# g rows stored whole per strip, last weight columns copied on chip, other homes for x and LoRA buffers, stored blocks in pairs

**Profiler page.** One profiled execution on the slowest core, in us unless ns is written; L12 is line 12 of the kernel. 1 busy time (PEld: TensorE's weight loads), 2 busy tenths in 40 slices (PEclk: granted clock), 3 DMA queues, 4 the chain that ended last, 5 costly groups with the idle time before them and its releaser, 6 DMA issues.

```text
span 2233.8 us, 26689 instructions
## 1 busy us (share of the span) xinstructions
PE 2072.4 (93%) x9488; PEld 1683.7 (75%) x9488; DVE 1649.6 (74%) x2478; ACT 808.1 (36%) x1163; POOL 46.3 (2%) x58
## 2 busy tenths in 40 slices
PE   3889998999899989979999999999988988998999
PEld 3767776777778767868878878878877776776787
DVE  8878877976897455476696696686678669777987
ACT  7634454555455323242242242242242223223221
POOL 4100000000000000000000000000000000000000
PEclk8999999999999999989999999999999999999999
DMA  9688888998888789943354555455466776776786
GB/s 265 222 230 218 215 256 205 266 273 225 253 243 251 235 232 240 256 123 121 128 167 166 172 188 168 157 204 170 140 217 213 269 257 221 260 243 243 248 279 222
DMA packets 403675, 483.62 MB, mean 217 GB/s; under 512 B 27976, under 2 KB 232968, under 8 KB 400344
## 3 DMA queue, kind: packets, MB, share of 16 engines
q1 hardware_dynamic: 400232, 470.88, 68.7%
q0 software_dynamic: 3312, 11.03, 1.5%
HBM read 303.15 MB, written 179.72 MB: 216 GB/s over the span
## 4 chain that ended last, share of the span: by engine, by line
PE 70%; DVE 11%; DMA 9%; SPq 4%; issue 4%; ACT 1%; DVEq 0%; ACTq 0%
PE ps L1702 21%; PE ps L1703 21%; PE ps L1704 21%; DMA xc_d<-rq 4%; SPq L534 3%; PE ps L1748 3%; PE ps L1717 2%; DMA rq<-xc_d 1%; PE ps L1775 1%; DVE xs L1394 1%; DVE temp L1528 1%; DMA temp<-acc_d 1%; DVE wb L1356 1%; DMA code_w<-in_L_ffn_codes_dram 1%; PE ps L1698 1%
## 5 line engine op out<-in xcount | busy, mean ns | idle before, releaser
L1702 PE MATMUL ps<-wb,xs 128*128 128x512 f32 x1568 | 620.5, 396 | 4.6 <-DVE e_sb L1419 2.5
L1703 PE MATMUL ps<-wb,xs 128*128 128x512 f32 x1568 | 618.6, 395 | 0.0
L1704 PE MATMUL ps<-wb,xs 128*128 128x512 f32 x1568 | 616.7, 393 | 0.0
L1702 PE MATMUL ps<-wq,tile 128*128 128x512 f32 x1088 | 473.9, 436 | 21.0 <-DVE tile L1231 21.0
L1704 PE MATMUL ps<-wq,tile 128*128 128x512 f32 x1088 | 431.3, 396 | 0.0
L1703 PE MATMUL ps<-wq,tile 128*128 128x512 f32 x1088 | 430.2, 395 | 0.0
L1702 PEld LDWEIGHTS ps<-wb,xs 128*128 128x128 f32 x1568 | 299.4, 191 | 65.3 <-issue 3.8
L1704 PEld LDWEIGHTS ps<-wb,xs 128*128 128x128 f32 x1568 | 298.7, 190 | 63.9
L1703 PEld LDWEIGHTS ps<-wb,xs 128*128 128x128 f32 x1568 | 298.9, 191 | 57.6
L1018 ACT CAST xs<-xr 128x512 fp32r<-128x512 f32 x224 | 139.2, 622 | 489.9 <-DVE xr L1370 168.3
L1702 PEld LDWEIGHTS ps<-wq,tile 128*128 128x128 f32 x1088 | 208.2, 191 | 91.7 <-issue 23.6
(11 more groups left out here) (117 smaller groups left out, 1906.8 us busy)
## 6 DMA issues: line engine op xcount, KB each, us to landing
raw<-in_L_cond_weight_dram SPq DMA_DIRECT2D x128, 512.0 KB, 6.4
x_raw<-xc_d SPq DMA_DIRECT2D x224, 256.0 KB, 3.5
o_sb<-acc_d SPq DMA_DIRECT2D x192, 256.0 KB, 4.3
xc_d<-rq SPq DMA_DIRECT2D x26, 1792.0 KB, 7.8
acc_d<-o_sb SPq DMA_DIRECT2D x128, 256.0 KB, 2.0
wc_d<-cs SPq DMA_DIRECT2D x62, 448.0 KB, 7.1
x_nat<-in_x_dram SPq DMA_DIRECT2D x104, 256.0 KB, 5.2
wr<-wc_d SPq DMA_DIRECT2D x24, 1024.0 KB, 6.5
```

The costliest lines, as they stand in the source:

```text
L1702: nc.tensor.matmul(out_ap, t_hi, m_hi, start=first, stop=False, skip_group_check=onto)
L1703: nc.tensor.matmul(out_ap, t_hi, m_lo, start=False, stop=False, skip_group_check=onto)
L1704: return nc.tensor.matmul(out_ap, t_lo, m_hi, start=False, stop=last, skip_group_check=onto)
```

**Timings so far.**

- median of 3 runs: 2236.76 us (2235.69 to 2241.15)
- profiled execution's own time: 2235.92 us
- its span: 2233.8 us
- busy: TensorE, VectorE, ScalarE: 2072.4 us (93%), 1649.6 us (74%), 808.1 us (36%)
- mean granted TensorE clock: 0.976 of full speed
- DMA share by stretch of 40 equal slices: about 0.9 in the first half, 0.4 to 0.8 in the second
- VectorE waiting for `temp` loads, 1650 to 2110 us: 30.8 us, 10 times

**Reference program.**

```python
low  = einsum('bsi,bri->bsr', x, lora_a[id])
h    = einsum('bsi,oi->bso', x, weight) + bias1 + scale[id] * einsum('bsr,bor->bso', low, lora_b[id])
w    = NF4[codes] * absmax_per_64
out  = x + einsum('bsd,od->bso', h, w) + bias2
```

**Change tried.** The g rows of a strip go whole into a new DRAM tensor `gs_d`, with one DMA for the hi and one for the lo part; three DMAs in DRAM spread them into `gi_d` later, at the start of the second phase. The last 128 columns of the first four weight blocks, which were stored and loaded again in a second part, are copied in SBUF by ScalarE, and the first phase's blocks are made whole and not in two parts. The first x blocks wait for less and two of them have other homes. Bias rows, `low_st` and `restk` have other homes, and the constant rows of `low_st` are set once. `temp` is two buffers of two blocks each, so that stored blocks are loaded and stored in pairs. On VectorE the LoRA additions stand one product earlier, and `sum_low` one or two.

```diff
-    TEMPS = 3
+    TEMPS = 2
-        x_raw = [... (176, 178, 180, 182, 184, 186, 196, 198)]
+        x_raw = [... (176, 178, 180, 182, 184, 186, 156, 158)]
-        low_st = [at(f"low_st{b}", 158 + b, [P, 2, P], F32R) for b in range(2)]
+        low_st0, low_st1 = at("low_st0", 205.25, [P, 2, P], F32R), at("low_st1", 204, [P, 6, P], F32R)
+        low_st = [low_st0[:, :, :], low_st1[:, 0:6:5, :]]
-        temp = [at(f"temp{i}", kb, [P, QW], F32) for i, kb in enumerate((192, 194, 156))]
+        temp = [at(f"temp{i}", 192 + 4 * i, [P, 2, QW], F32) for i in range(TEMPS)]
...
             def store_g(j):
-                for half, src, done, firsts in ((HI, g_hi, s_ghi, (0, 2 * R)), (LO, g_lo, s_glo, (R,))):
+                for half, src, done in ((HI, g_hi, s_ghi), (LO, g_lo, s_glo)):
                     sp.wait_ge(done, j + 1)
-                    for first in firsts:
-                        for t in range(NB):
-                            dst = gi_d[t, first:first + R, :].rearrange("r (u j e) -> r u j e", j=NS, e=P)[:, :, j, :]
-                            sp.dma_start(dst, src[t * R:(t + 1) * R, :]...).then_inc(s_gst, 16)
+                    dst = gs_d[half].rearrange("r (u t e) -> r u t e", t=NS, e=P)[:, :, j, :]
+                    sp.dma_start(dst, src[:, :]...).then_inc(s_gst, 16)
+            def gather_g():
+                sp.wait_ge(s_gst, 32 * NS)
+                for first, half in ((0, HI), (R, LO), (2 * R, HI)):
+                    sp.dma_start(gi_d[:, first:first + R, :], gs_d[half].rearrange("(t r) o -> t r o", r=R)
+                                 ).then_inc(s_gat, 16)
...
 # load_x of the first round
                 elif role == A12:
-                    sp.wait_ge(s_wst, 32 * HK * NS)
+                    sp.wait_ge(s_acc, JOBS)
+                elif role == A11:
+                    sp.wait_ge(s_tr, 4 * UNITS)
+                    sp.wait_ge(s_xst, 16 * 8)
+                else:
+                    sp.wait_ge(s_xst, 16 * UNITS)
...
 # end of the first half, SyncE
-                        sp.wait_ge(s_xst, 16 * UNITS)
...
+                        store_w_sums(j, 6)          # after the x loads of job 15
...
-                    load_w(0, HOMES[0][B11], 0, 0, END)
-                    load_w(0, HOMES[0][T3], 0, 1, END)
                     sp.wait_ge(s_wquarter, 1)
-                    load_w(0, HOMES[0][B21], 1, 0, PART)
-                    store_last_a11()
-                    sp.wait_ge(s_wst0, 32)
-                    load_w(0, HOMES[0][B22], 1, 1, END)
-                    load_w(0, HOMES[0][B21], 1, 0, END)
+                    load_first_w(B21, 1, 0)
-            store_w_sums(NS - 1, HK - 1)
             load_x(0, A12, 0)
             load_x(0, A12, 1)
+            store_w_sums(NS - 1, HK - 1)
...
 # ScalarE
+            def copy_last_columns(role, d):
+                act.wait_ge(s_eye, 2 * NS - 1 if role in (B11, T3) else 2 * NS)
...
+                nc.scalar.copy(wr[HOMES[0][role]][:, LO, HH - 1, (NS - 1) * P:], cs[:, A11, d * P:(d + 1) * P]
+                               ).then_inc(s_wcp, 1)
...
 # load_temp, store_temp: one DMA for both blocks
-                sp.wait_ge(s_ze, e + 1)
-                sp.dma_start(acc_d[..., t, r, d], temp[e % TEMPS][:, :]).then_inc(s_tst[e % TEMPS], 16)
+                sp.wait_ge(s_ze, 2 * e + 2)
+                sp.dma_start(acc_d[..., t, :, d].rearrange("r p o -> p r o"),
+                             temp[e % TEMPS][:, :, :]).then_inc(s_tst[e % TEMPS], 16)
...
 # VectorE, loop over products
-                for image, i_z, ext, d in images_at(n - 1):
+                for image, i_z, ext, d in images_at(n):
                     add_lora(image, i_z, ext, d)
+                if i in (12, 13) and it < FINAL:
+                    sum_low(it + i - 12)
...
-                if i == 0 and 0 < q <= FINAL // 2:
-                    sum_low(it - 1)
-                    if it < FINAL:
-                        other_a_lo(it + 1)
-                if i == 13 and it < FINAL:
-                    sum_low(it)
-                    if it + 2 < FINAL:
-                        other_a_lo(it + 2)
+                if i in (12, 13) and it + 2 < FINAL:
+                    other_a_lo(it + 2 + i - 12)
...
 # TensorE, restack
-                pe.wait_ge(s_low, 2 * FINAL)
+                pe.wait_ge(s_low, 2 * (FINAL if PHASES[ph] == A22 else FINAL - NT))
```

More of the change, by code:

```diff
@@ L189, in splits_before @@
     def splits_before(ph, role):
-        if ph == 0:
-            return max(i for i, (r, _) in enumerate(FIRST_SPLITS) if r == role) + 1
-        return len(FIRST_SPLITS) + NF * (ph - 1) + role + 1
+        return NF * ph + role + 1
     def number(it, pos):
@@ L209, in sum_count @@
         return 8 * q + 2 * (pos - 1) + b + 1
[L211 to L214, removed]
     def images_at(n):
@@ L223, in images_at, with ext_number, ext_pair, ext_of @@
         return found
-    def ext_number(image, r):
+    def ext_number(image):
         rnd, slot = divmod(image, len(Z_SLOTS))
[L227 to L236, removed]
+        return 4 * rnd + sum(z[1] for z in Z_SLOTS[:slot])
+    def ext_pair(e):
+        rnd, i = divmod(e, 4)
+        _, _, b, d = [z for z in Z_SLOTS if z[1]][i]
+        return 2 * (Z_FIRST + rnd) + b, d
+    def ext_of(ph, t, d):
+        return next(e for e in range(4 * Z_ROUNDS) if ext_pair(e) == (NT * ph + t, d))
     def loaded(it):
@@ L251, in adaln_ffn_kernel @@
     a_sel_d = nc.dram_tensor("a_sel_d", [NB, P, 3 * HK * R], F32).ap()
+    gs_d = nc.dram_tensor("gs_d", [2, NB * R, D], F32).ap()
     gi_d = nc.dram_tensor("gi_d", [NB, GR, D], F32).ap()
@@ L295, in adaln_ffn_kernel @@
         xr = [at(f"xr{f}", kb, [P, 2, HH, P], F32) for f, kb in enumerate(xs_kb)]
-        x_raw = [at(f"x_raw{i}", kb, [P, HH, P], F32) for i, kb in enumerate((176, 178, 180, 182, 184, 186, 196, 198))]
+        x_raw = [at(f"x_raw{i}", kb, [P, HH, P], F32) for i, kb in enumerate((176, 178, 180, 182, 184, 186, 156, 158))]
         o_sb = [at(f"o_sb{i}", 112 + 8 * i, [P, 2, 2, QW], F32) for i in range(2)]
@@ L379, in adaln_ffn_kernel @@
         s_eye = sem("identity_added")
-        s_wst0 = sem("last_a11_block_stored")
+        s_gat = sem("g_rows_gathered")
         s_zero = sem("pads_set")
         s_wld = [sem(f"weight_block_loaded{i}") for i in range(8)]
+        s_wcp = sem("last_weight_columns_copied")
         s_t12 = sem("t1_t2_made")
@@ L516, in store_w_sums @@
                 sp.wait_ge(s_tcomb, 4 * (HK * j + q + 1))
-                f = slice(A12 if (j, q) == (NS - 1, HK - 1) else A11, NF)
                 for d in range(2):
[L519 to L526, removed]
+                    sp.dma_start(wc_d[:, kh, d, :, kk, j, :].rearrange("f p e -> p f e"),
+                                 cs[:, :, d * P:(d + 1) * P]).then_inc(s_wst, 16)
             def store_g(j):
-                for half, src, done, firsts in ((HI, g_hi, s_ghi, (0, 2 * R)), (LO, g_lo, s_glo, (R,))):
+                for half, src, done in ((HI, g_hi, s_ghi), (LO, g_lo, s_glo)):
                     sp.wait_ge(done, j + 1)
-                    for first in firsts:
-                        for t in range(NB):
-                            dst = gi_d[t, first:first + R, :].rearrange("r (u j e) -> r u j e", j=NS, e=P)[:, :, j, :]
-                            sp.dma_start(dst, src[t * R:(t + 1) * R, :].bitcast(F32).rearrange("r (u e) -> r u e", e=P)
-                                         ).then_inc(s_gst, 16)
+                    dst = gs_d[half].rearrange("r (u t e) -> r u t e", t=NS, e=P)[:, :, j, :]
+                    sp.dma_start(dst, src[:, :].bitcast(F32).rearrange("r (u e) -> r u e", e=P)).then_inc(s_gst, 16)
+            def gather_g():
[3 more added lines that the diff above has]
+                                 ).then_inc(s_gat, 16)
             def store_bt(j):
@@ L540, in store_bt, with load_w, load_first_w @@
                              b_acc[j][0:2, :].rearrange("r (u e) -> r u e", e=P)).then_inc(s_btst, 16)
-            def load_w(ph, home, kh, d, ks=slice(0, HH)):
-                sp.dma_start(wr[home][:, LO, ks, :],
-                             wc_d[PHASES[ph], kh, d, :, ks, :, :].rearrange("p k t e -> p k (t e)")
+            def load_w(ph, home, kh, d):
+                sp.dma_start(wr[home][:, LO, :, :], wc_d[PHASES[ph], kh, d, :, :, :, :].rearrange("p k t e -> p k (t e)")
+                             ).then_inc(s_wld[home], 16)
+            def load_first_w(role, kh, d):
+                home, k = HOMES[0][role], HH - 1
+                sp.dma_start(wr[home][:, LO, 0:k, :],
+                             wc_d[PHASES[0], kh, d, :, 0:k, :, :].rearrange("p k t e -> p k (t e)")
+                             ).then_inc(s_wld[home], 16)
+                sp.dma_start(wr[home][:, LO, k, 0:(NS - 1) * P],
+                             wc_d[PHASES[0], kh, d, :, k, 0:NS - 1, :].rearrange("p t e -> p (t e)")
                              ).then_inc(s_wld[home], 16)
@@ L575, in load_block @@
```

(182 more changed lines are left out.)

30 lines of the change are left out of this document (10 added, 20 removed).

**Effect.** The kernel now needs 3.8% less time.

The changed kernel takes 2152.38 us (median of 4 runs, 2148.81 to 2155.02) against 2236.23 us before on the same chip: a ratio of 0.9622, 95% interval 0.9599 to 0.9645, or 83.85 us less. The profiled execution has a span of 2152.9 us (2233.8 before) and a mean granted clock of 0.986 (0.976 before). TensorE was busy for 2056.0 us, 95% of the span. Of the 80.9 us by which the span is shorter, 64.5 are time in which it stood still; the other 16.4 (2072.4 less 2056.0) are busy time, about as many matmuls at a higher mean clock.

A forecast was written before the change was run, and what follows sets the result against it. TensorE, busy for 93% of the span, was taken as the bound almost everywhere, leaving gaps and lost clock to win. The terms summed to 83 us, of which 73 were taken: 2164 us, range 2135 to 2195.

The forecast's parts named there:

- new waits of VectorE: Whole kernel: VectorE's in-order stream may turn part of the gain into new waits, so 73 us taken instead of 83.
- the strips: Starts of four strips: two store issues instead of 24 end the queueing of loads; 25 us of waits, 8 of clock.
- the restack: Middle of the kernel: the restack asks for fewer low sums; perhaps 5 us gained.
- the LoRA stage: LoRA stage: pair buffers and additions one product earlier cut TensorE's 35.6 us of waits; 25 us, and 4 of clock.
- the seam of the halves: Between the halves: columns copied on chip, x blocks not waiting for all weight sums; 9 us gained.
- the rest of the middle: Middle apart from the restack: low products summed two steps earlier remove most of a 9.5 us wait; 7 us.
- the gather: Spreading of g rows in DRAM: moves to the half where DMA is little used; no cost was put on it.
- summing the low products earlier: Middle of the kernel: done two steps earlier, it takes away most of 9.5 us of waits; 7 us gained.
- The danger that the forecast named: LoRA additions: VectorE waits about 1.5 us at each of 64, x splits come late; about 2250 us; chance of slower 0.04.

**Why the prediction was right, but for the gather.**

The forecast was 2164 us, range 2135 to 2195; the kernel takes 2152.4 us, 83.85 us less than before. The sum of its terms was 83 us, of which 10 were then taken off for new waits of VectorE. That the sum itself came so near is partly luck: the stretches of the trace gave 5.7 us more than put for the strips, 2.9 for the restack and 0.8 for the LoRA stage, and 2.5 less for the seam of the halves, 2.3 for the rest of the middle and 6.1 for the gather.

The main cause is the freed order of DMA issues at the strip starts. Before, SyncE issued 24 small stores of g rows there, 18.5 us in a row at the second strip, and the loads of the next weight tile and x group stood behind them. With two issues the four strips take 837.2 us where they took 875.9. With 24 stores put back, at the changed kernel's bytes, they take 876.3 us and the kernel 2194.4 us; with the two g stores kept and 22 stores put behind them that nobody waits for, the kernel takes 2193.1 us. So the held queue is enough to lose it all, and neither the bytes nor VectorE's wait for the g rows is needed for that. The forecast named this mechanism and took 25 us of waits and 8 of clock for it; the size was 38.7 us. Of the two waits that it counted from, for x groups and for split tiles, 37.2 us, the change left 8.6: 28.6 us, near the 25. The rest, some 10 us where 8 were put, is the clock: in the strips TensorE's busy time fell from 832.5 to 822.3 us, with a mean granted clock of 0.98 before and 0.99 after. Before, the clock fell at each of the four gaps: to 0.76 in the 20 us of the last strip's gap, and at the first three as follows (windows: length; busy PE, PEld, DVE, ACT, POOL; clock; DMA share; GB/s):

```profile
120.00:140.00 20.00, 14.19 (x55) 11.21 (x54) 15.28 (x25) 9.36 (x13) 1.05 (x1) 0.83 1.03 268
...
340.00:360.00 20.00, 11.38 (x50) 8.45 (x49) 10.28 (x18) 5.84 (x9) 0.00 (x0) 0.83 0.68 147
...
560.00:580.00 20.00, 16.25 (x71) 12.37 (x69) 14.47 (x23) 6.44 (x9) 0.00 (x0) 0.91 0.87 243
```

In the changed kernel it is 0.91 at the first strip's start (120 to 140 us) and 1.00 at the other three.

The second cause is the LoRA stage, forecast at 25 us of waits and 4 of clock, measured at 29.8 us (399.0 to 369.2). The forecast named two reasons together, the earlier place of the additions and the pair buffers, and both hold, at different places. With the additions put back by one product, the kernel takes 2178.9 us and loses everything inside the phases (273.2 to 289.2 us). With single buffers put back, it takes 2164.6 us and loses mostly at the two phase seams (96.0 to 107.8 us), where VectorE has weights to make as well and is busy for 95% of the time, so a late load has little slack.

The step that failed is the gather, the three DMAs in DRAM that spread the g rows at the start of the second phase. The forecast let it move "to the half where DMA is little used", at no price. The mean share of busy DMA is low there, but the three DMAs of 1 MB were issued just ahead of block loads that VectorE needed next: one of those took 16.3 us to land, and the seam into the second phase became 6.1 us longer (78.4 to 84.5). With the gather cut into 24 pieces a round later this seam is back at 78.3 us and the kernel takes 2146.6 us. The Trainium skill (DMA: Bandwidth & Descriptors, Queues, rings and completion order) says that on each DMA engine descriptors are taken in the order of the ring. The trace agrees: while the gather's 64 KB packets ran eight at a time (1100.8 to 1117.6 us), one half of the packets of the block transfers behind it was through by 1110 us and the other half began only after 1116, and with the gather in pieces elsewhere the same loads land in 2.9 to 5.6 us.

Of the smaller terms, summing the low products earlier was put at 7 us; from the seam of the halves to the LoRA stage, apart from the seam with the gather, the kernel gained 4.7. The wait for low sums (9.5 us) is gone, but waits for block sums, 3.6 us apart from the 5.4 at the gather, came in their place. The seam between the halves was put at 9 us and gave 6.5; which of its parts did it, the columns copied on chip, the earlier x loads or the new order of VectorE, was not tried and stays open. The first restack, which now asks for fewer low sums, was put at 5 us and gave 7.9, of which 3.4 hang on the additions' place.

The danger that the forecast named, VectorE waiting some 1.5 us at each of 64 additions and the x splits behind them coming late, came in part and was harmless. VectorE now meets additions before TensorE has made their images, as its waits in the changed kernel show (from 1600 to 2010 us; total us, times, longest):

```profile
DVE temp L1555 <- PE ps L1789: 23.4, 16, 2.2
DVE o_sb L1555 <- PE ps L1789: 20.4, 16, 2.2
```

That is 43.8 us in 32 waits, 1.4 us each: the size that was feared, at half as many places. But from 1600 to 2010 us TensorE has no wait for a split of x, and its waits at the images for additions to stored blocks fell from 35.6 to 5.1 us. So the 10 us taken off the sum for such waits were not needed.

**What to carry to other kernels.**

Where one engine issues nearly all DMAs, a burst of small ones can cost not its bytes but the delay of the loads behind it; count issues between a load's trigger and its place in the queue, and merge or move what stands ahead. The reverse holds for a single large transfer: put it where no urgent load comes right behind it, however low the mean DMA share of that half is. Here it was moved and cut up at once, and both together took its cost away. An engine that works in order may be made to wait more, if the wait goes to where it has slack and the bottleneck's buffers come free earlier.

**What the runs showed of the hardware that was not expected.**

An issue of a small store holds the queue about as long as that of a large one. The 24 stores of g rows took a median of 0.59 us of SyncE each before (32 KB each), while a store of all 256 KB took 0.62 us for the hi rows and 1.02 us for the lo rows. In landing the small ones were quicker, 2.0 us in the median against 7.3, and still the strips became 38.7 us shorter with the large ones, since it was the issues that stood in the way of the loads.

In the changed kernel a large transfer held up one half of the transfers behind it and let the other half pass. The gather's three 1 MB DMAs in DRAM ran eight packets of 64 KB at a time, about 2.4 to 3.3 us each, and the half of the following transfers that was not behind them was through 6 us before the other half began, while the DMA share of the 16 engines was 0.53 (1110 to 1115 us) and 0.39 (1115 to 1120 us).
